# A signal of its own for the router weights, and three expert loads moved ahead of the last head loads in a two-layer transformer on eight cores

## The chip, the cores and the metric

The kernel runs as one launch on the eight cores of one Trainium2 chip. Each core has TensorE (PE), VectorE (DVE), ScalarE (ACT), GpSimd (POOL) and SyncE (SP), which here issues the loads and stores. The metric is the device time in microseconds of the slowest core. Cores 0 to 3 lie on one die and cores 4 to 7 on the other.

## The reference

One sequence of 2048 tokens of width 256 goes through two layers. Both read a layer-normed input and add an attention and a feed-forward part to the residual:

```python
xn = _layernorm(x, axis=-1)
x = x + _L0_attn_ref(xn, ...) + _L0_ffn_ref(xn, ...)
xn = _layernorm(x, axis=-1)
x = x + _L1_attn_ref(xn, ...) + _L1_ffn_ref(xn, ...)
```

Layer 0 is a linear attention and a gated feed-forward with 2:4 sparsity. Layer 1, in which the change lies, is this:

```python
q = (x @ Wq + bq).reshape(b, h, t, dh)           # h = 16, dh = 128
k = (x @ Wk + bk).reshape(b, t, h, dh).transpose(0, 2, 3, 1)
v = (x @ Wv + bv).reshape(b, t, h, dh).transpose(0, 2, 1, 3)
weights = jax.nn.softmax(einsum('bhtd,bhds->bhts', q, k) * scale + mask)
out = einsum('bhts,bhsd->bhtd', weights, v) ... @ Wo + bo

scores = jax.nn.softmax(xt @ Wg.T, axis=-1)      # 16 experts, 4 groups
# the best 2 groups, in them the best 4 experts, their scores as weights
h = silu(einsum('td,eid->eti', xt, W1)) * einsum('td,eid->eti', xt, W3)
y = einsum('etd,te->td', einsum('eti,edi->etd', h, W2), combine)
z = silu(xt @ Ws1.T) * (xt @ Ws3.T) @ Ws2.T      # shared experts
```

## The kernel before, in words

Every core computes all of layer 0. In layer 1 a core owns one token in eight. Every 32-bit matmul is done in three products of a rounded part and a remainder (names ending in h and l), so each weight is first "split": ScalarE copies it into the rounded part (`weights_hi`, line 1581) and another engine subtracts that from the original to get the remainder (GpSimd at line 1673; VectorE at line 1849 for load 2 alone).

Layer 1 is in `attention_and_outputs`. Its order on TensorE is as follows.

- Attention runs in N = 17 steps of up to 2048 score columns (`steps`, `STEP_SECS`). In step i TensorE computes scores of step i + 1 (line 1366), transposes the softmax of step i (`turn`, line 1387) and multiplies it with the normed tokens (`values`, line 1397). The softmax of a step lies in `pr[i % 2]`, one half of the 32 KB buffer `qp`. Each finished block of transposes adds one to `pT_ps`, four per step (TC = 4).
- In step 0, between the scores of step 1 and the first transposes, stand the router's matmuls (`logits`, line 1416). They need `wg` split: ScalarE at line 1607, VectorE at line 1811. Their bank of PSUM is that of the second block of transposes, which therefore waits for VectorE's copy of the logits.
- During the last step, i = 16, TensorE begins the value heads (`head`, line 1442), 16 in all, and then the output projection (`output_weights`, line 1456), head after head.
- Then come 25 expert units of 128 hidden rows (`up`, line 1478, and four units later `down`, line 1488).

SP issues the loads in the order in which its program is written, and each entry waits for its own condition. First stand `wg`, `bv`, `bo1`, `perm` and `tie` (lines 1306 to 1310), where all but `perm` add 16 to the one semaphore `b_in`. ScalarE waits for 64 of it ahead of line 1607, GpSimd ahead of its addition of `bo1` to `resid` (line 1665), VectorE ahead of the use of `tie` in step 3.

Then come the weight loads (`weights_in(k)`, line 1322): k = 0 to 3 are quarters of `wv`, 4 to 7 quarters of `wo1`, 8 to 32 the expert units. They go through six staging slots; `slot(k)` says which. Slots 0 to 2 lie in `stg`, slots 3 to 5 in `qp`, where the softmax was. Loads up to 7 use slots 0 to 2 only; loads 8, 9 and 10 are the first in slots 3, 4 and 5. A load waits until the load before it in its slot has been split (`w_hi` and `w_lo`). A first load of slots 3 to 5 waits for `pT_ps` to reach N * TC. Loads 0 to 4 stand ahead of the combine table, which the router leaves in DRAM and from which `combine_in(u)` (line 1329) reads rows back. After `combine_in(0)` to `(3)` stand loads 5 to 13, in order, and then for each unit u load 14 + u and `combine_in(u + 4)`; the latter waits for unit u's product (`hc_rdy`).

After the attention, `qp` also holds `sg`, the result of the SiLU, and `y`, the output.

## Time and profile before

| | us |
|---|---|
| time, median of 3 runs | 587.69 (587.11 to 588.44) |
| the profiled execution, its own time | 588.88 |
| its span, first to last instruction on core 7 | 587.0 |
| spans of the eight cores | 572.5 to 587.0 |
| TensorE busy on core 7 | 555.2 (95%) |
| VectorE, ScalarE, GpSimd busy on core 7 | 340.6, 298.9, 137.6 |

The times of the profile are microseconds from the start of the span of the core that a view shows, so they can be compared between cores only roughly. PE is TensorE's matmuls and PEclk the clock that was granted to it, as a share of full. "[3.12 <-DVE wgl L1811]" behind an instruction says how long its engine was idle ahead of it, and what ended that. SPq is the queue of SP, whose rows show when a load was issued.

### The profile page before, as it was taken

To read this page: it belongs to the slowest core of one execution; us is meant where nothing else is said; L and a number is where in the kernel's file an instruction comes from. 1 tells how busy PE (TensorE), PEld (TensorE's weight loads), DVE (VectorE), ACT (ScalarE), POOL (GpSimd) and SP (SyncE) were. 2 spreads that over 40 slices of the span, in tenths; PEclk is the share of its full clock that TensorE was granted. 3 is DMA by queue.
4 is the path that set the end of the run, shared out by engine and by line. 5 is a ranking of instruction groups with operands and counts; after the bars stand their busy time and mean duration, and the time that the engine had idled before them with its cause. 6 is when DMAs were issued, how large, how long until landed. Compare 5 with 4: busy or idle time off the path is not lost.

```text
span 587.0 us, 9488 instructions; the slowest of 8 cores (572.5 to 587.0 us)
## 1 busy us (share of the span) xinstructions
PE 555.2 (95%) x3664; PEld 501.7 (85%) x3664; DVE 340.6 (58%) x675; ACT 298.9 (51%) x553; POOL 137.6 (23%) x78
## 2 busy tenths in 40 slices
PE   4889999999999989797999999999999999998998
PEld 3678878888889878676999999999989999998997
DVE  4854489798979896744444454444444445314454
ACT  2787743357364573642455444334444445565553
POOL 0148512110020112850011000000000000477883
PEclk9999999999999999887999999999999999999999
DMA  8701021000000000132011000000001000375882
GB/s 205 199 24 49 18 73 37 0 6 1 1 6 1 5 6 4 37 53 81 1 37 37 1 2 0 1 1 2 1 1 38 1 1 1 69 228 152 242 222 78
DMA packets 15854, 28.18 MB, mean 48 GB/s; under 512 B 2481, under 2 KB 9794, under 8 KB 15810
## 3 DMA queue, kind: packets, MB, share of 16 engines
q1 hardware_dynamic: 15810, 27.58, 17.4%
q8 instruction: 29, 0.48, 0.3%
q14 instruction: 15, 0.12, 0.1%
HBM read 27.03 MB, written 0.28 MB: 47 GB/s over the span
## 4 chain that ended last, share of the span: by engine, by line
PE 49%; DMA 3%; SPq 1%; ACT 1%; POOL 1%; DVE 1%; issue 0%; DVEq 0%; POOLq 0%
PE ps L1397 17%; PE ps L1366 15%; PE ps L1387 5%; PE ps L1478 5%; PE ps L1488 3%; DMA tie<-in_tie 1%; PE ps L1405 1%; DMA pr<-in_wexp 1%; DMA stg<-in_wo 1%; PE ps L1456 1%; POOL w0l L1673 1%; PE ps L1442 1%; SPq L1329 1%; ACT w0h L1581 1%; PE ps L1416 0%
## 5 line engine op out<-in xcount | busy, mean ns | idle before, releaser
L1680 DVE TENSOR_REDUCE mx<-ps 128x1 f32<-128x1024 f32 (+7 forms) x48 | 42.5, 910 | 105.8 <-PE ps L1366 100.3
L1673 POOL TENSOR_TENSOR w0l<-stg,w0h 128x768 fp32r<-128x768 f32 (+1 forms) x19 | 38.6, 2046 | 241.3 <-ACT w0h L1581 241.3
L1397 PE MATMUL ps<-w0h 128*128 128x256 f32 x272 | 78.2, 288 | 0.0
L1397 PE MATMUL ps<-w0h,w0l 128*128 128x256 f32 x272 | 76.9, 283 | 0.0
L1397 PE MATMUL ps<-w0l,w0h 128*128 128x256 f32 x272 | 76.9, 283 | 0.0
L1554 ACT ACTIVATE w0h<-ps 128x512 fp32r<-128x512 f32 x68 | 37.3, 596 | 64.7 <-PE ps L1387 64.5
L1366 PE MATMUL ps<-xTh,qkh 128*128 128x512 f32 (+2 forms) x158 | 62.0, 392 | 0.5 <-PEq L256 0.5
L1547 ACT ACTIVATE pr<-ps,nb 128x1024 f32<-128x1024 f32 (+7 forms) x48 | 41.1, 863 | 40.4 <-DVE nb L1690 33.5
L1366 PE MATMUL ps<-xTh,qkl 128*128 128x512 f32 (+2 forms) x158 | 58.1, 368 | 0.0
L1366 PE MATMUL ps<-xTl,qkh 128*128 128x512 f32 (+2 forms) x158 | 57.9, 367 | 0.0
L1710 DVE TENSOR_TENSOR w0l<-ps,w0h 128x512 fp32r<-128x512 f32 x68 | 43.9, 684 | 16.2 <-ACT w0h L1554 16.2
L444 PE MATMUL ps<-xTh,w0h 128*128 128x512 f32 x128 | 51.7, 404 | 1.0 <-DVE hh L941 1.0
L1397 PEld LDWEIGHTS ps<-w0h 128*128 128x128 f32 x272 | 52.2, 192 | 0.0
L1397 PEld LDWEIGHTS ps<-w0l,w0h 128*128 128x128 f32 x272 | 52.1, 192 | 0.0
L1397 PEld LDWEIGHTS ps<-w0h,w0l 128*128 128x128 f32 x272 | 52.0, 191 | 0.0
L444 PE MATMUL ps<-xTh,w0l 128*128 128x512 f32 x128 | 50.0, 390 | 0.0
L444 PE MATMUL ps<-xTl,w0h 128*128 128x512 f32 x128 | 50.0, 390 | 0.0
L1387 PE MATMUL ps<-ident,pr 128*128 128x128 f32 x272 | 37.0, 280 | 0.7 <-DVE w0l L1710 0.6
L465 PE MATMUL ps<-w0h,hsh 128*128 128x256 f32 x128 | 36.3, 283 | 0.5 <-DVE hsl L971 0.5
L1387 PEld LDWEIGHTS ps<-ident,pr 128*128 128x128 f32 x272 | 32.5, 144 | 4.6 <-issue 1.5
L465 PE MATMUL ps<-w0h,hsl 128*128 128x256 f32 x128 | 36.2, 283 | 0.0
L465 PE MATMUL ps<-w0l,hsh 128*128 128x256 f32 x128 | 36.2, 283 | 0.0
(248 smaller groups left out, 1473.9 us busy)
## 6 DMA issues: line engine op xcount, KB each, us to landing
pr<-in_wexp SPq DMA_DIRECT2D x13, 384.0 KB, 6.7
stg<-in_wexp SPq DMA_DIRECT2D x12, 384.0 KB, 5.2
stg<-in_w SPq DMA_DIRECT2D x6, 512.0 KB, 5.1
stg<-in_wk SPq DMA_DIRECT2D x4, 512.0 KB, 4.2
stg<-in_wv SPq DMA_DIRECT2D x4, 512.0 KB, 8.5
stg<-in_wo SPq DMA_DIRECT2D x4, 512.0 KB, 5.2
acc<-in_x SPq DMA_DIRECT2D x3, 512.0 KB, 11.3
cst<-ctab SPq DMA_DIRECT2D x11, 128.0 KB, 4.8
```

The lines of the kernel that those rows point to most:

```text
L444: e = nc.tensor.matmul(ps[:, pair("gu", u) + g, :], w[a][:, o:o + P], x[b][:, k, cols(n)], start=c == 0, stop=c == 5)
L465: e = nc.tensor.matmul(ps[:, t // 2, (t % 2) * D:(t % 2 + 1) * D], hs[a][:, j, t * P:(t + 1) * P], w[b][:, o:o + D], start=s == 0 and t % ...
L1366: e = nc.tensor.matmul(flat(a, a + w), place(qk[x], j, g)[:, k, :], xT[y][:, k, tok:tok + w], start=n == 0, stop=n == 5 and not ends, skip ...
L1387: e = nc.tensor.transpose(ps[:, turned(c), k * P:(k + 1) * P], pr[i % 2][:, t * P:(t + 1) * P], ident[:])
L1397: e = nc.tensor.matmul(ps[:, 6 + u % 2, 0:D], pt[a][:, t, :], w[b][:, token_tile(t - at):token_tile(t - at) + D], start=t == at and k == 0 ...
L1478: e = nc.tensor.matmul(ps[:, bank(u), z * OWN:(z + 1) * OWN], ring[a][u % RING][:, c + k * P:c + (k + 1) * P], xo[b][:, k, :], start=i == ...
L1488: e = nc.tensor.matmul(ps[:, Y + t, 0:D], hp[a][:, u % HSLOTS, t * P:(t + 1) * P], ring[b][u % RING][:, W2:W2 + D], start=False, stop=u == ...
L1547: nc.scalar.activation(pr[i % 2][:, a:b], flat(a, b), ACT.Exp, bias=nb[:, i % 2, k:k + 1], scale=SCALE, accum_out=rs[:, i, x:x + 1]).then_ ...
L1554: nc.scalar.activation(pth[:, c * TC:(c + 1) * TC, :], ps[:, turned(c), :].rearrange("p (t x) -> p t x", x=P), ACT.Copy).then_inc(pt_hi, 1)
L1673: nc.gpsimd.tensor_tensor(b, staged(k), a.bitcast(F32), ALU.subtract).then_inc(w_lo, 1)
L1680: nc.vector.tensor_reduce(mx[:, i % 2, x:x + 1], flat(a, b), AX.X, ALU.max).then_inc(mx_rdy, 1)
L1710: nc.vector.tensor_tensor(ptl[:, c * TC:(c + 1) * TC, :], ps[:, turned(c), :].rearrange("p (t x) -> p t x", x=P), pth[:, c * TC:(c + 1) * ...
```

## The change

`wg` gets a semaphore of its own, `wg_in`, and ScalarE waits for that one ahead of line 1607. `b_in` now counts three loads, so its waits go to 48, and the first value head waits for it on ScalarE and VectorE, since those read `bv`.

The three staging slots in `qp` get new places: slots 3 and 4 lie in `pr[1]`, which the last step does not use as N is odd, and slot 5 at the start of `pr[0]`. The first loads of slots 3 and 4 wait for `pT_ps` to reach (N - 1) * TC, that of slot 5 for N * TC as before. `sg` and `y` move to behind slot 5. On SP, loads 8, 9 and 10 now stand ahead of loads 5, 6 and 7; the rest of the order stays.

```diff
@@ -1216,9 +1216,10 @@
     hh, hl = [x[:, 0, 0:HSLOTS, :] for x in (qkh, qkl)]
 
     free = qp[:].rearrange("p k t -> p (k t)")
-    more = free[:, 0:STAGED * UW].rearrange("p (s c) -> p s c", s=STAGED)
-    sg = free[:, STAGED * UW:STAGED * UW + 2 * OWN].rearrange("p (s x) -> p s x", s=2)
-    y = free[:, STAGED * UW + 2 * OWN:STAGED * UW + 2 * OWN + MT * D]
+    assert N % 2 == 1
+    more = [free[:, a:a + UW] for a in (T, T + UW, 0)]
+    sg = free[:, UW:UW + 2 * OWN].rearrange("p (s x) -> p s x", s=2)
+    y = free[:, UW + 2 * OWN:UW + 2 * OWN + MT * D]
 
     e0, e1 = [cst[:, x:x + 2, :].rearrange("p s (a b) -> p s a b", b=E) for x in (0, 2)]
 
@@ -1232,9 +1233,9 @@
     oT, o, xo, hp = (qkh, qkl), (oh, ol), (xoh, xol), (hh, hl)
     w_in = [sem(f"o_w_in{k}") for k in range(2 * STAGED)]
     cw_in = [sem(f"o_cw_in{k}") for k in range(CSLOTS)]
-    (perm_in, yt_rdy, b_in, xo_rdy, w_hi, w_lo, wg_hi, wg_lo, lg_ps, mx_set, rex_rdy, r_v, cb_rdy, cT_set, cT_ps, cT_rdy, ct_out,
+    (perm_in, wg_in, yt_rdy, b_in, xo_rdy, w_hi, w_lo, wg_hi, wg_lo, lg_ps, mx_set, rex_rdy, r_v, cb_rdy, cT_set, cT_ps, cT_rdy, ct_out,
      v_ps, o_hi, o_lo, wo_ps, u_ps, sg_rdy, h_rdy, hc_rdy, h_hi, h_lo, dn_ps, bo_add, y_rdy, stored) = [sem("o_" + s) for s in (
-         "perm_in yt_rdy b_in xo_rdy w_hi w_lo wg_hi wg_lo lg_ps mx_set rex_rdy r_v cb_rdy cT_set cT_ps cT_rdy ct_out "
+         "perm_in wg_in yt_rdy b_in xo_rdy w_hi w_lo wg_hi wg_lo lg_ps mx_set rex_rdy r_v cb_rdy cT_set cT_ps cT_rdy ct_out "
          "v_ps o_hi o_lo wo_ps u_ps sg_rdy h_rdy hc_rdy h_hi h_lo dn_ps bo_add y_rdy stored").split()]
 
     def slot(k):
@@ -1247,7 +1248,7 @@
 
     def staged(k):
         s, n = slot(k), WC if k < 2 * NW else UW
-        return estg[:, s, 0:n] if s < STAGED else more[:, s - STAGED, :]
+        return estg[:, s, 0:n] if s < STAGED else more[s - STAGED]
 
     def split_at(k):
 
@@ -1303,7 +1304,7 @@
     with nc.Block() as block:
         @block.sync
         def _(sp):
-            sp.dma_start(wg[:], d["wg"]).then_inc(b_in, 16)
+            sp.dma_start(wg[:], d["wg"]).then_inc(wg_in, 16)
             sp.dma_start(bv[:], d["bv1"]).then_inc(b_in, 16)
             sp.dma_start(bo1[:], d["bo1"].partition_broadcast(P)).then_inc(b_in, 16)
             sp.dma_start(perm[:], d["perm"]).then_inc(perm_in, 16)
@@ -1316,7 +1317,7 @@
                     sp.wait_ge(w_lo, earlier[-1] + 1)
                 elif slot(k) >= STAGED:
 
-                    sp.wait_ge(pT_ps, N * TC)
+                    sp.wait_ge(pT_ps, (N if slot(k) == 2 * STAGED - 1 else N - 1) * TC)
                 src = (d["wv"][:, k * WC:(k + 1) * WC] if k < NW else d["wo1"][:, (k - NW) * WC:(k - NW + 1) * WC] if k < 2 * NW
                        else d["wexp"][:, k - 2 * NW, :])
                 sp.dma_start(staged(k), src).then_inc(w_in[slot(k)], 16)
@@ -1336,7 +1337,11 @@
             sp.wait_ge(ct_out, 16)
             for u in range(CSLOTS):
                 combine_in(u)
-            for k in range(STAGED + EARLY, 2 * NW + 2 * STAGED):
+            for k in range(2 * NW, 2 * NW + STAGED):
+                weights_in(k)
+            for k in range(STAGED + EARLY, 2 * NW):
+                weights_in(k)
+            for k in range(2 * NW + STAGED, 2 * NW + 2 * STAGED):
                 weights_in(k)
             for u in range(NI1):
                 if u + 2 * STAGED < NI1:
@@ -1581,6 +1586,8 @@
                 nc.scalar.activation(split_at(k)[0], staged(k), ACT.Copy).then_inc(w_hi, 1)
 
             def head_hi(h):
+                if h == 0:
+                    act.wait_ge(b_in, 48)
                 act.wait_ge(v_ps, h + 1)
                 nc.scalar.activation(oh[:, h, :], ps[:, head_bank(h), 0:OWN], ACT.Identity, bias=bv[:, h:h + 1]).then_inc(o_hi, 1)
 
@@ -1603,7 +1610,7 @@
                 exp(0, x)
             for i in range(N):
                 if i == 0:
-                    act.wait_ge(b_in, 64)
+                    act.wait_ge(wg_in, 16)
                     nc.scalar.activation(wgh[:], wg[:], ACT.Copy).then_inc(wg_hi, 1)
                 if i == CHOICE:
                     act.wait_ge(mx_set, 3)
@@ -1661,7 +1668,7 @@
                                       b[:].rearrange("p k (t r s) -> p k t r s", r=R, s=CORES)[:, :, :, :, 0].bitcast(F32)).then_inc(xo_rdy, 1)
             nc.gpsimd.memset(cb[:, :, E:E + 1], 1.0)
             nc.gpsimd.memset(cT32[:], 0.0).then_inc(cT_set, 1)
-            pool.wait_ge(b_in, 64)
+            pool.wait_ge(b_in, 48)
             nc.gpsimd.tensor_tensor(resid[:], resid[:], bo1[:].unsqueeze(1).broadcast_to([P, MT, D]), ALU.add).then_inc(bo_add, 1)
             for k in range(LOADS):
                 if k == EARLY:
@@ -1748,7 +1755,7 @@
                 nc.vector.tensor_tensor(c1[:], col, row, ALU.is_equal).then_inc(r_v, 1)
 
             def group_ties():
-                dve.wait_ge(b_in, 64)
+                dve.wait_ge(b_in, 48)
                 dve.wait_ge(r_v, 6)
                 nc.vector.tensor_tensor(c1[:], c1[:], tie[:, 0:G, 0:G].unsqueeze(1).broadcast_to([P, MT, G, G]), ALU.mult).then_inc(r_v, 1)
                 dve.wait_ge(r_v, 7)
@@ -1793,6 +1800,8 @@
                 nc.vector.tensor_copy(cT32[:, :, 0:E + 1], cb[:]).then_inc(cb_rdy, 1)
 
             def head_lo(h):
+                if h == 0:
+                    dve.wait_ge(b_in, 48)
                 dve.wait_ge(o_hi, h + 1)
                 nc.vector.scalar_tensor_tensor(ol[:, h, :], ps[:, head_bank(h), 0:OWN], bv[:, h:h + 1], oh[:, h, :].bitcast(F32),
                                                ALU.add, ALU.subtract).then_inc(o_lo, 1)
```

## Rows read from the trace of the kernel before

**Rows 1.** The list of cores: span and mean granted clock.
```profile
core 3: 584.9 us, clock 0.979
...
core 5: 572.5 us, clock 0.997
...
core 7: 587.0 us, clock 0.985
```

**Rows 2.** Two lines of cores 5, 7, 3: count, ns min/median/max, first to last start us.
```profile
L1366 PE MATMUL ps<-xTh,qkh x158: 278/395/481, 253.2 to 475.6; 128*128 128x512 f32 x110, 128*128 128x256 f32 x32, 128*128 128x384 f32 x16
L1442 PE MATMUL ps<-qkh,w0h x32: 282/284/367, 485.3 to 502.7; 128*128 128x256 f32 x32
...
L1366 PE MATMUL ps<-xTh,qkh x158: 277/390/775, 256.6 to 484.6; 128*128 128x512 f32 x110, 128*128 128x256 f32 x32, 128*128 128x384 f32 x16
L1442 PE MATMUL ps<-qkh,w0h x32: 282/284/367, 494.2 to 511.6; 128*128 128x256 f32 x32
...
L1366 PE MATMUL ps<-xTh,qkh x158: 277/395/775, 259.3 to 486.3; 128*128 128x512 f32 x110, 128*128 128x256 f32 x32, 128*128 128x384 f32 x16
L1442 PE MATMUL ps<-qkh,w0h x32: 282/284/369, 496.0 to 513.4; 128*128 128x256 f32 x32
```

**Rows 3.** Chain of waits of core 7, attention's start: start us, us, what.
```profile
258.92 7.21 DMA tie<-in_tie
...
266.16 0.24 ACT wgh L1607
...
266.42 1.10 DVE wgl L1811
```

**Rows 4.** TensorE's timeline on core 7, the first router matmul.
```profile
267.66 0.25 PE L1416 MATMUL ps<-wgh,xoh 128*128 128x16 f32 x1 [3.12 <-DVE wgl L1811]
```

**Rows 5.** The load of `wg` on core 7.
```profile
DMA to landing us min/median/max: 1.8/1.8/1.8
```

**Rows 6.** Core 7 by stretches: length, busy us of engines, PEclk, DMA share, GB/s.
```profile
268.00:272.00 4.00, 4.00 (x21) 3.90 (x21) 1.75 (x5) 0.84 (x2) 0.00 (x0) 0.52 0.14 57
272.00:276.00 4.00, 4.00 (x17) 3.32 (x16) 1.25 (x5) 1.18 (x3) 0.00 (x0) 0.63 0.00 0
```

**Rows 7.** TensorE's waits on core 5: total, times, longest.
```profile
PE ps L1416 <- DVE wgl L1811: 0.8, 1, 0.8
```

**Rows 8.** SP's timeline on core 7.
```profile
505.20 6.43 SPq L1322 DMA_DIRECT2D stg<-in_wo  x3
511.69 1.67 SPq L1322 DMA_DIRECT2D pr<-in_wexp  x3
```

**Rows 9.** The load issued at 505.20 on core 7, and the chain behind the next.
```profile
stg<-in_wo SPq DMA_DIRECT2D x1, 512.0 KB, 4.2
...
508.96 6.33 DMA stg<-in_wo
...
516.45 2.39 POOL w0l L1673
```

**Rows 10.** TensorE's timeline on core 7, the ninth output head.
```profile
518.98 0.35 PE L1456 MATMUL ps<-w0h,xTh 128*128 128x256 f32 x1 [1.07 <-POOL w0l L1673]
```

**Rows 11.** Core 7, the eighth expert unit: TensorE's timeline and a stretch.
```profile
540.61 0.36 PE L1478 MATMUL ps<-xoh,w0h 128*128 128x256 f32 x1 [2.33 <-ACT w0h L1581]
...
540.00:544.00 4.00, 3.40 (x18) 3.43 (x19) 2.73 (x9) 3.53 (x9) 4.00 (x3) 0.65 0.59 156
```

**Rows 12.** ScalarE's timeline on core 7, end of step 0's last exponential.
```profile
263.61 0.19 ACT L1547 ACTIVATION_READ_ACCUMULATOR pr<-ps,nb 128x1 f32 x1
```

**Rows 13.** VectorE's subtraction on core 2, GpSimd's addition on core 7.
```profile
265.90 0.19 DVE L1811 TENSOR_TENSOR wgl<-wg,wgh 128x32 fp32r<-128x32 f32 x1 [1.39 <-ACT wgh L1607]
...
266.20 1.26 POOL L1665 TENSOR_TENSOR resid<-resid,bo 128x512 f32<-128x512 f32 x1 [7.23 <-DMA tie<-in_tie]
```

**Rows 14.** Core 2 by stretches.
```profile
256.00:260.00 4.00, 2.98 (x8) 2.12 (x9) 0.00 (x0) 1.79 (x3) 2.66 (x5) 0.60 0.14 22
```

**Rows 15.** Loads 6 and 7 of core 5, median us to landing.
```profile
stg<-in_wo SPq DMA_DIRECT2D x2, 512.0 KB, 4.8
```

## The prediction

> **What bounds the kernel now.** The time is that of the slowest of eight cores, so I read each view core by core. The list of cores first [rows 1]: core 7 ends at 587.0 us and core 5, which runs the same program on other tokens, at 572.5. TensorE works 95% of the span, so the question is what the late cores lose that core 5 does not, and whether the change touches it.
>
> Second, two landmarks: the first attention matmul (line 1366) and the first value-head matmul (line 1442) [rows 2]. Core 5 takes 485.3 - 253.2 = 232.1 us for the attention and 572.5 - 485.3 = 87.2 us for all that follows. Core 7 takes 494.2 - 256.6 = 237.6 and 92.8; core 3 takes 496.0 - 259.3 = 236.7 and 88.9, and starts last of the three.
>
> Third, the chain of waits of core 7 at the start of the attention [rows 3]. The load of `tie` is 7.21 us in flight; behind it come ScalarE's copy of `wg` and VectorE's subtraction, and TensorE stands idle 3.12 us ahead of the router's matmuls, from 264.54 to 267.66 [rows 4]. `wg` itself landed 1.8 us after its issue [rows 5]; it is issued four loads ahead of `tie`, so it was there by 260.7 at the latest. Its users wait for 64 on a semaphore that four loads share, so they wait for the last of the four.
>
> Fourth, the clock behind that gap [rows 6]. Having been idle for 3 us, core 7 works from 268 to 276 at a granted clock of 0.52 and 0.63: mostly the lower of the two levels, 1.2 GHz for 2.4. That loses 4 x 0.48 + 4 x 0.37 = 3.4 us of work. The landmarks say the same. Core 5 has a router gap too, of 0.8 us [rows 7], so its attention without one is 232.1 - 0.8 = 231.3. Core 7 takes 237.6 - 3.1 = 234.5 without its gap, 3.2 us more. Gap and clock together cost core 7 237.6 - 231.3 = 6.3 us, and core 3, by the same subtraction, 5.4.
>
> Fifth, the tail of core 7. SP issues the last three loads of the output weights from 505.20 on, and three expert loads of 384 KB right behind them at 511.69 [rows 8]. I number the weight loads as the code does: 0 to 3 are `wv`, 4 to 7 `wo1`, 8 and up the expert units. Load 5 lands in 4.2 us; load 6, issued at 508.96, takes 6.33, and its split ends at 516.45 + 2.39 = 518.84 [rows 9]. TensorE, which wanted it at 517.91, waits 1.07 us [rows 10]. A larger gap, 2.33 us, comes at the eighth expert unit, with a clock of 0.65 behind it [rows 11].
>
> **Part one, the signal of `wg`.** No instruction is added. The waits at head 0 on both engines come over 220 us after those loads have landed and are already met: nothing. ScalarE is free when the exponentials of step 0 end, 263.61 + 0.19 = 263.80 [rows 12]; the copy takes 0.24 [rows 3] and the subtraction 0.19 where nothing runs beside it [rows 13]. With a few hundredths per signal, the router's weights are split at 264.3, before TensorE runs out at 264.54. So the gap goes, and with it, by core 5's example, the low clock. What is late next is VectorE's copy of the logits, which the second block of transposes waits for; it is short and the first block covers it. If that cover failed it would cost a few tenths.
>
> On core 7 the subtraction took 1.10 us, GpSimd's addition to `resid` having started 0.2 us before it for 1.26 us; on core 2 it took 0.19 [rows 3, 13]. The two still meet on a core where `tie` lands just as the exponentials end, and there up to 1.10 - 0.19 = 0.9 us stays. The Trainium skill, GPSIMD Engine Reference, section 8 "Key points", says that GpSimd and VectorE share their SBUF interfaces and contend when a VectorE instruction has two SBUF inputs, as this one has. By that rule a core that overlaps keeps 0.9 us and its sum below is 0.9 higher; without it, 0.
>
> Bounds for the slowest core: from all of 5.4 us gained (attention 231.3) to only the idle part gained and 3.2 us of clock kept (234.5). I take 231.3, since core 5 shows it.
>
> **Part two, the moved loads.** Loads 8 and 9 leave SP when step N-2 has been turned, just ahead of the last score matmuls, which end at 485.0 [rows 2]; load 10 leaves when the last step has been turned, at 494.2. Load 5 leaves at 505.20 as before, since it waits for another split, so the wait placed ahead of it is over 11 us early and holds nothing up; behind it on SP stand only loads 6, 7, 11 to 13, with their own waits. Should load 10's wait come later than that, all of `wo1` would be late by as much. What leaves the crowded stretch from 511.7 on is 3 x 384 = 1152 KB. Load 6 then has only load 7 beside it: between 4.2 us, load 5's time, and 6.33, nothing gained. I take 4.5, being nearer to load 5. It lands at 513.5, and since its split ended 3.55 us after it landed (515.29 to 518.84), it is ready at 517.0, ahead of 517.91. The 1.07 us go. Loads 8 to 10 have landed when GpSimd comes to them, which they had before as well, so nothing more is gained there.
>
> The gap at the eighth unit stays: its load's turn on SP stands behind combine rows that wait for the first unit's product, and that moves along with TensorE. It costs 2.33 + 4 x 0.35 = 3.7, with the end of the low clock about 4.0 us.
>
> **The sum.** Span of a core = start of its attention + 231.3 + 87.2 + what stays. Core 7: 256.6 + 318.5 + 4.0 = 579.1. Core 3: 259.3 + 231.3 + 88.9 = 579.5, with all of its tail kept. The slowest goes from 587.0 to 579.5, 7.5 us less. The profiled execution took 588.88, which is 1.9 over its span and 1.2 over the median of the three runs, 587.69. 588.88 - 7.5 = 581.4; the same saving from the median gives 580.2. Since the slowest core changes from 7 to 3, I forecast 581.0.
>
> **The rivals.** (a) As forecast, 581: chance 0.60.
>
> (b) The clock falls anyway. For it: core 2 worked at 0.60 from 256 to 260 [rows 14], ahead of any router gap, so the join of the two stages can do it too. Against: core 5's clock held. If core 3 keeps 3.2 us, 579.5 + 3.2 + 1.9 = 584.6. Chance 0.17.
>
> (c) The moved loads give nothing, load 6 having been held up by the other cores' loads and not by the three behind it. For it: core 5's loads 6 and 7 took 4.8 us each in the median with its own three right behind [rows 15]. Then core 7 ends at 256.6 + 231.3 + 92.8 = 580.7, time 582.6. Against: the other cores ask for 1152 KB less in that stretch too. Chance 0.14. The Trainium skill, "DMA: Bandwidth & Descriptors", section "Two DMAs through the same engine are not ordered", says that descriptors within one queue of an engine start in order. By that rule loads issued later can't overtake load 6, which is this rival and its 582.6.
>
> (d) No change: the late cores lose elsewhere what they win, because each removed pause moves the low clock to the next short one. 587.7. Chance 0.05.
>
> (e) Slower: the expert units starve. The cores reach line 1442 from 485.3 to 496.0 now; afterwards some 4 to 6 us apart, so their reloads coincide. The place is the eighth unit and the same slot's next turn. One gap of 2.33 us cost 4.0 with its clock. Two more on the slowest core give 581.0 + 8.0 = 589.0. It decides from about 2.3 us more per reload, twice. Against: core 5 ran the whole tail without such a loss while others loaded too. Chance 0.04.
>
> **The numbers.** 0.2% of 587.7 is 1.2 us, about what a measurement of this kernel can tell. (a), (b) and (c) are faster, 0.91; (d) 0.05; (e) 0.04. The range begins where nothing stays: 259.3 + 318.5 = 577.8, as time 579.7, less the 1.2 by which this execution lay over the median, 578.5. It ends at (b) with a microsecond of scatter, 585.5.
>
> **What the profile afterwards would show.** Right: the wait of line 1416 gone, or at most 0.9 us, on every core; granted clock 1.00 from there on; attention 231 to 233 us on every core; two expert loads issued during the last step; loads 6 and 7 landing in under 5.5 us; no gap over 0.3 us at line 1456; the gap of the eighth unit still there on some core. Wrong: a clock under 0.9 with no gap ahead of it (b), loads 6 and 7 still over 6 us (c), new waits at line 1478 on several cores (e).

## The result, and the profile after

| | before | after |
|---|---|---|
| time, median of 14 executions each | 587.12 us | 584.58 us |
| the profiled execution, its own time | 588.88 | 582.95 |
| its span, and the spans of the eight cores | 587.0 (572.5 to 587.0) | 581.2 (573.3 to 581.2) |

The ratio after to before is 0.9955, 95% interval 0.9933 to 0.9977: 2.6 us faster, where 6.7 were forecast. In some executions, whatever the kernel, the cores of one die or of both are granted a lower clock and take longer (one of the 14 after: 624.77 us, its slowest core at 0.87); the ratios, and the medians further down, leave those out. The two profiled executions differ by 5.9 us, but that of before lies 1.8 us above its median of these runs and that of after 1.6 below. A profile of one execution each would have shown more than twice the gain.

The list of cores after (span, mean granted clock) answers to [rows 1]:

```profile
core 0: 581.2 us, clock 0.997
core 1: 579.9 us, clock 0.994
...
core 5: 573.5 us, clock 0.997
...
core 7: 573.3 us, clock 0.997
```

Core 7, the slowest before, is now the fastest. The landmarks, first attention matmul and first value head, on core 0 and then core 7, answer to [rows 2]; the third row is the first up matmul on core 0:

```profile
L1371 PE MATMUL ps<-xTh,qkh x158: 277/395/765, 255.1 to 478.1; 128*128 128x512 f32 x110, 128*128 128x256 f32 x32, 128*128 128x384 f32 x16
L1447 PE MATMUL ps<-qkh,w0h x32: 282/284/366, 487.7 to 505.1; 128*128 128x256 f32 x32
...
L1371 PE MATMUL ps<-xTh,qkh x158: 277/395/481, 253.2 to 475.3; 128*128 128x512 f32 x110, 128*128 128x256 f32 x32, 128*128 128x384 f32 x16
L1447 PE MATMUL ps<-qkh,w0h x32: 281/284/369, 484.9 to 502.3; 128*128 128x256 f32 x32
...
L1483 PE MATMUL ps<-xoh,w0h x100: 277/283/469, 517.0 to 574.2; 128*128 128x256 f32 x100
```

Taken in the same way on every core, in us: the attention, from there to the first up matmul, and the tail from the first up matmul to the end.

| core | attention before | after | head to up before | after | tail before | after |
|---|---|---|---|---|---|---|
| 0 | 234.6 | 232.6 | 33.1 | 29.3 | 59.7 | 64.2 |
| 1 | 233.9 | 233.1 | 30.3 | 29.2 | 57.9 | 63.9 |
| 2 | 232.6 | 231.2 | 30.0 | 29.4 | 57.8 | 61.0 |
| 3 | 236.7 | 231.6 | 29.6 | 30.0 | 59.3 | 57.9 |
| 4 | 238.1 | 231.2 | 29.8 | 29.3 | 58.2 | 64.0 |
| 5 | 232.1 | 232.6 | 29.3 | 29.3 | 57.9 | 58.7 |
| 6 | 234.6 | 231.1 | 30.1 | 29.4 | 58.8 | 61.3 |
| 7 | 237.6 | 231.7 | 30.8 | 29.4 | 62.0 | 59.0 |

The first two stages do what was forecast. The wait for the router's weights, 3.12 us on core 7 [rows 4], is 0.38 us at most; that is core 1, TensorE's timeline:

```profile
263.36 0.25 PE L1421 MATMUL ps<-wgh,xoh 128*128 128x16 f32 x1 [0.38 <-DVE wgl L1820]
```

The clock behind it, 0.52 and 0.63 of full before [rows 6], stays at the upper level on every core (core 7; length, busy us of engines, PEclk, DMA share, GB/s):

```profile
260.00:264.00 4.00, 3.65 (x27) 3.04 (x26) 2.52 (x6) 1.05 (x4) 1.29 (x1) 1.00 0.82 302
264.00:268.00 4.00, 4.00 (x26) 3.25 (x25) 2.91 (x8) 1.85 (x5) 0.00 (x0) 1.00 0.03 12
268.00:272.00 4.00, 4.00 (x36) 4.00 (x35) 1.21 (x2) 2.92 (x7) 0.00 (x0) 1.00 0.01 4
```

The attention still differs by 2 us between the cores, and that lies ahead of the router: on cores 0, 1 and 5, at 232.6 to 233.1 us, the clock falls where the two layers meet, with no router wait to cause it. Core 5:

```profile
252.00:256.00 4.00, 3.08 (x8) 2.21 (x9) 0.01 (x1) 1.79 (x3) 2.54 (x5) 0.58 0.16 27
```

SyncE issues the expert loads during the last step, and the output weights behind them (core 0; against [rows 8, 9]); loads 5 to 7 take 4.7 us in the median there. It is load 7 that gains, not load 6: over the eight cores load 7 takes 4.09 to 6.31 us, where it took 4.95 to 7.05 before, and load 6 has a median of 5.0 us both times.

```profile
477.55 10.77 SPq L1323 DMA_DIRECT2D pr<-in_wexp  x3
498.70 6.41 SPq L1323 DMA_DIRECT2D stg<-in_wo  x3
...
stg<-in_wo SPq DMA_DIRECT2D x3, 512.0 KB, 4.7
```

The last column of the table takes it back. The tail was at its floor of 57.9 us or near it on most cores and now is up to 6.3 us over it. TensorE's waits in the experts, core 0 after:

```profile
531.98 0.36 PE L1483 MATMUL ps<-xoh,w0h 128*128 128x256 f32 x1 [1.74 <-issue]
534.88 0.35 PE L1483 MATMUL ps<-xoh,w0h 128*128 128x256 f32 x1 [0.52 <-ACT w0h L1586]
544.88 0.36 PE L1483 MATMUL ps<-xoh,w0h 128*128 128x256 f32 x1 [1.14 <-issue]
```

"issue" says that the profile saw nothing awaited, but the timelines of ScalarE and GpSimd do: a unit's split begins late, since its load is late, and its second half ends at 530.08 + 1.80 = 531.88, 0.10 us ahead of that matmul.

```profile
529.16 0.84 ACT L1586 ACTIVATE w0h<-pr 128x768 fp32r<-128x768 f32 x1 [5.55 <-DMA pr<-in_wexp]
...
530.08 1.80 POOL L1680 TENSOR_TENSOR w0l<-pr,w0h 128x768 fp32r<-128x768 f32 x1 [3.87 <-ACT w0h L1586]
```

This is load 15, the 8th unit's, issued at 521.12 right behind `combine_in(4)`. What SyncE issued from 520.2 to 521.5 on core 0 after (KB each, us to landing), and in the same place, 528.6 to 529.9, on core 0 before:

```profile
pr<-in_wexp SPq DMA_DIRECT2D x1, 384.0 KB, 8.0
cst<-ctab SPq DMA_DIRECT2D x1, 112.0 KB, 6.9
cst<-ctab SPq DMA_DIRECT2D x1, 16.0 KB, 1.5
```

```profile
pr<-in_wexp SPq DMA_DIRECT2D x1, 384.0 KB, 5.6
cst<-ctab SPq DMA_DIRECT2D x1, 112.0 KB, 3.7
```

A load that lands 2.4 us later could be short of bandwidth. It is not: in those microseconds the DMA engines of core 0 are all but idle, a share of 0.07, against 0.64 before.

```profile
521.00:525.00 4.00, 4.00 (x32) 3.90 (x32) 2.77 (x8) 2.51 (x6) 4.00 (x3) 1.00 0.07 24
```

```profile
529.40:533.40 4.00, 4.00 (x33) 3.89 (x32) 2.79 (x8) 2.53 (x6) 4.00 (x3) 1.00 0.64 106
```

The `combine_in` rows are odd transfers: every one of their 1 KB packets reads the same 1 KB row of the table in DRAM, once for each partition.

### The profile page after: what moved, and what is told of

Read it like the earlier page. It is cut to its first block, busy times and chain, and to the rows that moved or that the text cites. A ratio compares the mean times of both kernels' runs of the same rounds, so it can differ in the third digit from the quotient of the medians.

```text
span 581.2 us, 9490 instructions; the slowest of 8 cores (573.3 to 581.2 us)
## 1 busy us (share of the span) xinstructions
PE 550.1 (95%) x3664; PEld 495.5 (85%) x3664; DVE 339.4 (58%) x675; ACT 298.5 (51%) x553; POOL 137.7 (24%) x78
## 4 chain that ended last, share of the span: by engine, by line
PE 53%; DMA 1%; issue 1%; SPq 1%; ACT 0%; DVE 0%; DVEq 0%; ACTq 0%
PE ps L1402 17%; PE ps L1371 17%; PE ps L1483 5%; PE ps L1392 5%; PE ps L1493 3%; PE ps L1447 2%; PE ps L1461 2%; DMA stg<-in_wexp 1%; PE ps L1410 1%; SPq L1330 0%; PE ps L1378 0%; ACT w0h L1586 0%; PE ps L1421 0%; DVE w0l L1717 0%; ACT w0h L1559 0%
## 5 line engine op out<-in xcount | busy, mean ns | idle before, releaser
L1680 POOL TENSOR_TENSOR w0l<-stg,w0h 128x768 fp32r<-128x768 f32 (+1 forms) x19 | 38.7, 2053 | 234.6 <-ACT w0h L1586 234.6
L1371 PE MATMUL ps<-xTh,qkl 128*128 128x512 f32 (+2 forms) x158 | 58.1, 368 | 0.0
L1371 PE MATMUL ps<-xTl,qkh 128*128 128x512 f32 (+2 forms) x158 | 57.9, 367 | 0.0
L1392 PE MATMUL ps<-ident,pr 128*128 128x128 f32 x272 | 35.7, 273 | 0.7 <-DVE w0l L1717 0.6
L1371 PEld LDWEIGHTS ps<-xTh,qkh 128*128 128x128 f32 x158 | 30.4, 192 | 5.9 <-issue 2.8
```

What stands on the lines that cost most here:

```text
L1371: e = nc.tensor.matmul(flat(a, a + w), place(qk[x], j, g)[:, k, :], xT[y][:, k, tok:tok + w], start=n == 0, stop=n == 5 and not ends, skip ...
L1392: e = nc.tensor.transpose(ps[:, turned(c), k * P:(k + 1) * P], pr[i % 2][:, t * P:(t + 1) * P], ident[:])
L1680: nc.gpsimd.tensor_tensor(b, staged(k), a.bitcast(F32), ALU.subtract).then_inc(w_lo, 1)
```

## The experiments

Each kernel ran beside the kernel before on the same chip. Where one execution alone could be compared, its time stands in place of a ratio; e1 to e8 have few executions each, and wide intervals. "Tail" is as in the table above; "late" counts cores on which the first packet of load 15 (expert load number 8) came over 1.6 us after its issue; elsewhere it takes 1.0 to 1.5. In e3, e6, e8 to e11 and e13 to e17 load 15 is issued ahead of the rows, and other loads' packets are under way, so there 0 stands for a landing within 6 us. e4 and e5 leave work out, so their output is another: e4 loads half the columns of the later units, e5 weights the later units with the rows that are there.

| kernel | ratio | 95% interval | tails | late |
|---|---|---|---|---|
| the change, first measurement | 0.9955 | 0.9933 to 0.9977 | 57.9 to 64.2 | 4 |
| e7: the change again | 0.9952 | 0.9883 to 1.0022 | 57.9 to 63.5 | 4 |
| e1: signal alone | 0.9991 | 0.9904 to 1.0078 | 57.9 to 65.4 | 3 |
| e2: moved loads alone | 0.9989 | 0.9917 to 1.0060 | 57.9 to 58.8 | 0 |
| e4: half the bytes | none | 580.18 us, one execution | 57.8 to 59.7 | 3 |
| e6: reloads one unit ahead | none | 581.86 us, one execution | 57.9 to 60.6 | 0 |
| e3, e8: reloads three ahead | 0.9939; 0.9888 | 0.9881 to 0.9997; 0.9832 to 0.9944 | 57.9 to 61.6 | 0 |
| e5: no later rows | none | 579.48 us, one execution | 57.9 to 58.4 | 0 |
| e9: rows from ScalarE | 0.9927 | 0.9898 to 0.9956 | 57.8 to 63.4 | 0 |
| e10: e9 and three ahead | 0.9967 | 0.9931 to 1.0003 | 57.9 to 65.4 | 0 |
| e11: before, three ahead | 0.9988 | 0.9963 to 1.0014 | 57.8 to 60.9 | 0 |
| e12: rows from 16 copies | 0.9893 | 0.9854 to 0.9932 | 58.0 to 59.5 | 0 |
| e18: 128 copies | 1.0512 | 1.0485 to 1.0539 | 57.9 | 0 |
| e13, e17: 16 copies, three ahead | 0.9864; 0.9871 | 0.9824 to 0.9903; 0.9839 to 0.9904 | 57.8 to 58.1 | 0 |
| e14: those two, neither part | 0.9970 | 0.9948 to 0.9991 | 57.8 to 58.5 | 0 |
| e15: those two, signal | 0.9899 | 0.9871 to 0.9926 | 57.9 to 58.0 | 0 |
| e16: those two, moved loads | 0.9954 | 0.9937 to 0.9972 | 57.8 to 58.2 | 0 |

### Which part brings the late load

e1 keeps the first part of the diff (the semaphore `wg_in`), e2 the second (slots, order).

> The kernel before with the router weights' own semaphore and nothing else. Theory A (the cores, once in step, ask for their expert reloads together and slow each other): the gap at the router goes on every core and attention takes 231 to 233 us; the cores reach the expert units within some 5 us of each other, the loads of the eighth and ninth unit (15 and 16) take 7 to 9 us on several cores against 5.3 to 6.4 before, and several cores wait 0.5 to 2.4 us for them; the last loads of the output weights still take 5 to 7 us and cost up to 2 us of idle. Ratio to the kernel before 0.993 to 0.999. Theory B (the moved loads themselves upset the expert units): loads 15 and 16 stay at 5.3 to 6.4 us, no new waits, ratio 0.990 to 0.995, better than the whole change.

> The whole change less the signal: the router weights again share their semaphore, the three expert loads stay moved. Theory A: the router gap of 1 to 4 us and the low clock behind it are back on most cores and spread the cores again (8 to 11 us at the first expert unit); loads 6 and 7 take 4 to 5.2 us, no idle over 0.5 us at the output weights; loads 15 and 16 are back at 5.3 to 6.5 us and the waits at the expert units mostly gone. Ratio 0.996 to 1.0. Theory B: the waits of the expert units are there, with loads of 7 to 9 us, as in the whole change; ratio about 1.0 or above.

The stall comes with the signal alone. The attention ends more evenly, the cores enter the experts at 514.7 to 519.2 us, and seven of eight wait: six at the 8th unit, core 6 at the 10th. TensorE's waits of core 5 in e1, from 500 on (total, times, longest), with a tail of 65.4:

```profile
PE ps L1478 <- issue: 3.8, 2, 2.3
PE ps L1478 <- ACT w0h L1581: 1.4, 1, 1.4
```

In e2 the cores enter at 515.1 to 523.6, those of even number some 5 to 8 us after their neighbours, and none waits for over 0.46 us.

### Bytes, order, or the rows

e3 and e8 let SyncE issue each unit's reload three units earlier, e6 one. e4 halves the bytes from the 7th unit on. e5 reads no combine rows behind those of the first four units.

```diff
# e3, e8 (e6: + 1)
-            for k in range(2 * NW + STAGED, 2 * NW + 2 * STAGED):
+            for k in range(2 * NW + STAGED, 2 * NW + 3 * STAGED):
...
-                if u + 2 * STAGED < NI1:
-                    weights_in(2 * NW + u + 2 * STAGED)
+                if u + 3 * STAGED < NI1:
+                    weights_in(2 * NW + u + 3 * STAGED)
# e4
-                sp.dma_start(staged(k), src).then_inc(w_in[slot(k)], 16)
+                n = UW // 2 if k >= 2 * NW + 2 * STAGED else WC if k < 2 * NW else UW
+                sp.dma_start(staged(k)[:, 0:n], src[:, 0:n]).then_inc(w_in[slot(k)], 16)
# e5
-                for e, a, b in owners(u):
+                for e, a, b in owners(u) if u < CSLOTS else []:
...
-                dve.wait_ge(cw_in[u % CSLOTS], 16 * combine_loads(u))
+                dve.wait_ge(cw_in[u % CSLOTS], 16 * combine_loads(u % CSLOTS))
```

> The whole change, with the expert reloads issued three units earlier in SP's order: load 15 leaves as soon as its slot is free (about 517 us) and no longer behind the combine rows that wait for the first unit's product (about 521 us). Theory A: the loads still take 6 to 9 us, or more, but are 2 to 4 us earlier against their use, so the waits at the eighth to thirteenth unit go on all cores, the tail from the first expert unit is 58 to 59.5 us on all of them, and the ratio to the kernel before is 0.988 to 0.992. If bandwidth and not the time of issue is the limit, the same waits come back some units later and the ratio stays 0.994 to 0.997.

> The whole change, but from the seventh expert unit on only the first half of each unit's weight columns is loaded (the second half of a slot keeps what an earlier load left, so the output of those units is another). Same issues, same waits, half the bytes. Theory A: with half the traffic the reloads take 3.5 to 5 us, no waits at the expert units, the tail is 57.9 to 58.5 us on every core, ratio 0.986 to 0.991. If the latency of a load comes from something else than traffic (the issue, the semaphores), the loads stay at 5.5 to 9 us and the waits stay.

> The whole change, with the combine rows read from DRAM only for the first four units; the later units use the rows that are there, so the output differs in the weight of each expert. Theory A (the first combine rows that a core issues in the expert part, 1 KB packets from one table row, hold up the load queued behind them when the partner core of its pair issued its own a moment before): with no such rows the load of the 8th unit shows its first packet 1.0 us after its issue on every core and lands in 4 to 5 us, no wait of over 0.4 us at an up matmul, every core 57.9 from its first up matmul to its end, slowest span 576 to 578, ratio to before 0.986 to 0.991. Theory B (the cores in step compete for the weights themselves, the rows are bystanders): the first packet still comes 2.5 to 4.6 us late on three or four cores, waits of 0.5 to 2.4 us stay, slowest span 579 to 582, ratio 0.993 to 0.998.

> The whole change, with each reload of a unit one unit earlier in the order of SyncE's queue, so that the 8th unit's load stands ahead of the first combine rows of the expert part and the 9th unit's behind them. Theory A: the 8th unit's load is prompt (first packet +1.0 us), the 9th unit's takes the stall of 2.5 to 4.6 us but is issued some 3 us ahead of its need more than before, so waits shrink below 0.7 us; tails 57.9 to 59.5, slowest span 577 to 580, ratio 0.988 to 0.994. Theory B: the waits move by one unit and keep their sum of 3 to 6 us on the worst core; tails up to 64, ratio 0.993 to 0.998.

> The changed kernel once more, beside the two others and on the same chip as they. Theory A and B alike: ratio to before 0.993 to 0.998, tails 58 to 64 us, with the late first packet of the 8th unit's load on one core of most pairs, and the stalled core is the one whose partner issued its first rows less than 2.5 us before it. If no core shows the late packet although partners are within 2.5 us of each other, the pairing is wrong.

> The whole change with the reloads three units earlier, once more, for a comparison with the changed kernel on one chip. Both theories allow it to be better than the changed kernel; expected 0.5% below it (ratio to before 0.987 to 0.993) if the stall is what the change gave back, with tails of 57.9 to 60.6; equal to it within 0.2% if the stall of the profiles is not what the runs without a profile lose.

e4: load 15 has 192 KB instead of 384 and still takes 6.9 to 7.8 us on three cores, each with a wait of about 1.5 us. The bytes are not the cause. e5: with no rows in the way it lands in 3.1 to 3.6 us on all eight cores and TensorE has no wait in the experts that the profile lists (spans of cores 2 to 7: 572.8 to 576.8). Core 4 of e5, loads issued from 517.5 to 521:

```profile
pr<-in_wexp SPq DMA_DIRECT2D x2, 384.0 KB, 3.6
stg<-in_wexp SPq DMA_DIRECT2D x1, 384.0 KB, 4.3
```

So it is the rows. Reordering helps in part: load 15 no longer stands behind them, but later loads take 7 to 11 us and some cores still wait, up to 3.7 us over the floor. e7 repeats the pattern on cores 1, 3, 4 and 6 instead of 0, 2, 4 and 6, so it is no trait of particular cores.

### Another queue for the rows

```diff
# e9, on ScalarE; removed from SyncE's loop. e10 has the e3 edit as well
             def hidden_hi(u):
                 act.wait_ge(hc_rdy, u + 1)
+                if u + CSLOTS < NI1:
+                    for e, a, b in owners(u + CSLOTS):
+                        act.dma_start(cst[a:b, u % CSLOTS, :], ctab[e].partition_broadcast(b - a)).then_inc(cw_in[u % CSLOTS], 16)
```

> The whole change, with the combine rows of the fifth unit on issued from ScalarE's queue (at the place where ScalarE has waited for the same signal anyway), so that no reload stands behind them in SyncE's queue; the rows themselves, their number and their time stay as they were. Theory A1 (the reload is late because it stands behind the trickling rows in one queue): the 8th unit's load shows its first packet 1.0 us after its issue on every core, lands within 5.5 us, no wait of over 0.5 us at the 8th unit, tails 57.9 to 59, slowest span 577 to 579, ratio to before 0.986 to 0.992. Theory A2 (the rows hold up the DMA engines whatever queue they come from): first packets of the 8th unit's load still 2.5 to 4.6 us late on three or four cores, tails up to 64, ratio 0.993 to 0.998.

> Both mends at once: the reloads three units earlier in SyncE's queue and the rows from ScalarE's. Theory A1: at least as good as either alone, no waits at all, every tail 57.9 to 58.5, slowest span 576.5 to 578, ratio to before 0.985 to 0.990. Theory A2: like the three-units-earlier kernel, ratio 0.989 to 0.994, tails to 61.

> The kernel before, with nothing but its reloads three units earlier in SyncE's queue. It had no wait at its 8th unit, so if the reordering only takes back what the cores in step lose, it is worth nothing here: ratio 0.997 to 1.003, tails 57.9 to 59, the waits at the output matmuls for the output weights as before. If it gains by itself (some other wait), 0.988 to 0.994, and then the change would add little to it.

Theory A1 fell. Load 15 is prompt, since SyncE, free of the waits for the rows, issues it about 3 us before them; but the loads that share the time with the rows are as late as ever. Core 5 of e9, issued from 519 to 536, tail 63.4:

```profile
stg<-in_wexp SPq DMA_DIRECT2D x4, 384.0 KB, 9.2
pr<-in_wexp SPq DMA_DIRECT2D x3, 384.0 KB, 10.3
cst<-ctab ACTq DMA_DIRECT2D x2, 112.0 KB, 7.9
```

What holds up the loads is not the queue. e10, which adds the earlier reloads, came out worse than both theories allowed (0.9967, tails to 65.4); nothing here says why. The Trainium skill, "DMA: Bandwidth & Descriptors", section "Issuing engines are not separate DMA queues", says that DMAs run on the same 16 DMA engines whichever engine started them, and interleave; these rows agree, as the loads of SyncE's queue take 9.2 and 10.3 us beside rows from ScalarE's. e11 shows the reordering to be worth nothing measurable where the cores are apart.

### One row read 128 times, or small packets as such

```diff
# e12 (e13: with the e3 edit)
-    ctab = nc.dram_tensor("ctab", (E + 1, OWN), F32, kind="Internal").ap()
+    ctab = nc.dram_tensor("ctab", (E + 1, COPIES, OWN), F32, kind="Internal").ap()      # COPIES = 16
...
-            sp.dma_start(ctab, cT[0:E + 1, :]).then_inc(ct_out, 16)
+            sp.dma_start(ctab, cT[0:E + 1, :].unsqueeze(1).broadcast_to([E + 1, COPIES, OWN])).then_inc(ct_out, 16)
...
-                    sp.dma_start(cst[a:b, u % CSLOTS, :], ctab[e].partition_broadcast(b - a)).then_inc(cw_in[u % CSLOTS], 16)
+                    n = (b - a) // COPIES
+                    sp.dma_start(cst[a:b, u % CSLOTS, :], ctab[e].unsqueeze(0).broadcast_to([n, COPIES, OWN])).then_inc(cw_in[u % CSLOTS], 16)
# e18: COPIES is 128, and a row load reads ctab[e, a:b, :]
```

> The whole change, with the table of combine rows written to DRAM in 16 copies side by side and each row load reading them in turn; as many packets of 1 KB and as many loads as before. Theory A3 (the rows trickle since 128 packets read one and the same row): the first row loads of the expert part land in 2.5 to 3.5 us instead of 3.5 to 8, the 8th unit's load is prompt on every core, no wait at the up matmuls, tails 57.9 to 58.5, slowest span 576.5 to 578, ratio to before 0.985 to 0.990. Theory A4 (it is the number of small packets, wherever they read): nothing changes, late first packets of 2.5 to 4.6 us on three or four cores, tails to 64, ratio 0.993 to 0.998.

> The 16 copies with the reloads three units earlier. Theory A3: no waits, tails 57.9 to 58, ratio 0.985 to 0.990, later loads 4 to 6 us instead of 7 to 10. Theory A4: like the three-units-earlier kernel, 0.989 to 0.994, tails to 61, later loads 7 to 10 us.

> The whole change in its own order of loads, with the table in 128 copies, one for each partition, so that every packet of a row load reads a place of its own and the packets are spread over the DMA engines as before (over 750 packets of 4 bytes in the expert part of core 0, as against 816 before and 548 with 16 copies). Theory A3 (reading one row 128 times is what makes the row loads trickle): the rows issued ahead of the 8th unit's load land in 2 to 3.5 us, that load shows its first packet within 1.5 us and lands within 5 us on every core, tails 57.9 to 59.5, ratio to before 0.986 to 0.992. Theory A5 (the spread over the engines is what mended it): the stall is back, first packets 2.5 to 4.6 us late on three or four cores, the rows take 3.5 to 8 us, tails to 64, ratio 0.993 to 0.998.

With 16 copies, load 15 shows its first packet 1.0 to 1.2 us after its issue on all eight cores. Core 0 of e12, issued from 520.9 to 522.4, and the stretch from the issue of load 15 on, where the engines' share is 0.66 and not 0.07:

```profile
pr<-in_wexp SPq DMA_DIRECT2D x1, 384.0 KB, 3.5
...
522.00:526.00 4.00, 4.00 (x32) 3.89 (x31) 2.26 (x7) 2.52 (x6) 4.00 (x3) 1.00 0.66 156
```

Two misses of theory A3: e12 keeps waits of up to 1.1 us at its last units (tails to 59.5), and in e13 and e17 the later loads still take up to 9.3 us, where 4 to 6 were expected; issued three units ahead, they hold nothing up.

The pattern of e12 also spreads the packets otherwise over the engines: in the experts core 0 has 564 packets of 4 bytes, the signals of the transfers' ends, where the change has 864. e18 keeps the plain pattern (848) and changes only the place read. The rows and load 15 of core 0:

```profile
pr<-in_wexp SPq DMA_DIRECT2D x1, 384.0 KB, 3.7
cst<-ctab SPq DMA_DIRECT2D x1, 112.0 KB, 2.0
```

The 112 KB row load takes 2.0 us, after 6.9 in the change and 3.7 before; all eight tails are 57.9. Theory A3 stands: it is the reading of one row. e18 alone would leave a doubt, since in three of its four pairs of neighbouring cores the first rows are issued 2.2 to 3.2 us apart, and pairs that far apart stall little or not at all (see "What stays open"). But its cores 4 and 5 are 1.8 us apart, and two pairs of e12 0.4 and 1.0 us, as near as those that stalled, and none of these stalls: first packets after 1.0 to 1.2 us. As a kernel e18 is useless, and my expectation of its time was wrong, because the 2.2 MB table takes so long to write that loads 5 to 10 behind it come late. TensorE, core 0:

```profile
542.09 0.55 PE L1461 MATMUL ps<-w0h,xTh 128*128 128x256 f32 x1 [34.37 <-DVE xTl L1806]
```

The line named is not the cause; SyncE issues no weight load between 305.3 and 529.0, where the change issues load 8 at 477.6: its wait for the table stands in between, and the engines moved 24 to 28 GB/s while the table was written.

### What the two parts are worth without the stall

e14 to e17 have the 16 copies and the three units' lead in common, and neither part of the change, the signal, the moved loads, both.

> The kernel before with the two mends (16 copies of the table, reloads three units ahead) and neither part of the change. Theory P (the parts are worth what was forecast, the row stall took it back): the mends give little here, since the cores of before were apart; tails 57.9 on every core, but starts of the experts spread from 514 to 525 by the low clock; ratio to before 0.995 to 1.000. Theory Q (the mends do most of it and the parts are worth little): 0.986 to 0.992, near to the kernel with everything.

> The two mends and the signal alone. Theory P: starts of the experts 514 to 519 on every core, a wait of up to 1.2 us at the output matmuls on some cores, slowest span 577 to 579, ratio 0.987 to 0.991, so 0.7 to 1.0% from the neither-part kernel. Theory Q: within 0.3% of the neither-part kernel.

> The two mends and the moved loads alone. Theory P: starts of the experts still spread to 523 or 524 by the router wait and the low clock, no wait at the output matmuls, tails 57.9; ratio 0.993 to 0.998, some 0.2% better than the neither-part kernel. Theory Q: within 0.2% of both others.

> The two mends and both parts, once more, beside the three others. Theory P: slowest span 575.5 to 577.5, ratio 0.984 to 0.988, 1.0 to 1.2% below the neither-part kernel, which is the forecast's 7.5 us or more. Theory Q: within 0.4% of the neither-part kernel.

Theory P holds. From neither part to both the ratio falls from 0.9970 to 0.9871, 1.0%; the medians of e14, e15, e16 and e17 are 583.9, 579.6, 583.2 and 578.5 us, 5.4 us between the ends. The signal gives 4.3 of it, the moved loads 0.7 without the signal and 1.1 with it. The signal's share is clear; the two differences for the moved loads are smaller than the intervals of the ratios (0.2 to 0.3%, 1 to 2 us). Core 3 of e14, which has 2.70 us of router wait, and core 0 of e17, whose end was that kernel's last and whose subtraction ran beside GpSimd's addition:

```profile
267.62 0.25 PE L1418 MATMUL ps<-wgh,xoh 128*128 128x16 f32 x1 [2.70 <-DVE wgl L1813]
...
268.00:272.00 4.00, 4.00 (x21) 3.81 (x22) 2.05 (x6) 1.20 (x2) 0.00 (x0) 0.58 0.08 33
```

```profile
core 0: 577.1 us, clock 0.985
core 1: 575.0 us, clock 0.988
...
263.60 1.18 DVE L1822 TENSOR_TENSOR wgl<-wg,wgh 128x32 fp32r<-128x32 f32 x1 [1.39 <-ACT wgh L1616]
...
263.46 1.28 POOL L1674 TENSOR_TENSOR resid<-resid,bo 128x512 f32<-128x512 f32 x1 [4.83 <-DMA tie<-in_tie]
...
264.93 0.25 PE L1423 MATMUL ps<-wgh,xoh 128*128 128x16 f32 x1 [0.76 <-DVE wgl L1822]
...
268.00:272.00 4.00, 4.00 (x18) 3.28 (x17) 1.61 (x5) 1.35 (x3) 0.00 (x0) 0.69 0.05 20
```

e13 and e17, one kernel measured twice, are the fastest of all: 578.7 and 578.5 us in the median, 1.3% below the kernel before and 0.8% below the change (0.9871 / 0.9955 = 0.992).

The low clock behind that wait of 0.76 us is not a rule. Core 3 of e15 waits 0.80 us and core 6 of e15 0.76, and both keep the upper level; so does core 5 before, with 0.8 us. Core 3 of e15:

```profile
265.32 0.25 PE L1418 MATMUL ps<-wgh,xoh 128*128 128x16 f32 x1 [0.80 <-DVE wgl L1817]
...
264.00:268.00 4.00, 3.20 (x25) 2.68 (x24) 2.97 (x7) 0.66 (x2) 1.12 (x1) 1.00 0.96 307
268.00:272.00 4.00, 4.00 (x26) 3.29 (x25) 3.10 (x8) 1.84 (x5) 0.00 (x0) 1.00 0.12 43
```

### What stays open: the pair of cores

Within a pair (0 and 1, 2 and 3, 4 and 5, 6 and 7) only one core stalls, the one whose first rows in the experts were issued later. Over the six profiles of before, the change, e1, e2, e4 and e7, 24 pairs, by how much later that was (each core's time counts from its own start, so roughly):

| issued later than the partner by | pairs | first packet of load 15, later core | earlier core |
|---|---|---|---|
| 0.0 to 2.1 us | 10 | +3.2 to +4.6 us | +1.0 to +1.1 us |
| 2.4 to 2.7 us | 4 | +1.8 to +3.7 | +1.0 to +1.5 |
| 3.2 to 10.3 us | 10 | +1.0 to +1.5 | +1.0 to +1.2 |

That would be why the change met it: before, the cores of a pair were over 3 us apart, and the signal brought them together. But it is a pattern seen, not an experiment: no kernel held the cores of a pair apart and left all else as it was.

## Why the prediction was wrong

**The signal.** Right in mechanism. The wait went on every core (at most 0.38 us), the clock behind it stayed up, and the attention takes 231.1 to 233.1 us where I took 231.3. The 0.9 us that I named as left over where the two engines meet is real: in e17 the subtraction takes 1.18 us on core 0 instead of 0.19, a gap of 0.76 follows, and a clock of 0.88 and 0.69 around and behind it, which I had not priced and which costs 4 x 0.12 + 4 x 0.31 = 1.7 us more. The rule of the Trainium skill that I cited there, GPSIMD Engine Reference, "Key points", agrees with this row. Rival (b) had a part in it too, at the place that it named: on cores 0, 1 and 5 the low clock at the join of the layers is most of what leaves the attention 1.5 to 2.0 us over the 231.1 of the best core.

**The moved loads.** They are issued during the last step, and the wait at the output heads is gone but for 0.51 us on core 3. The load that they had held up is load 7 rather than load 6, on which the sum laid it: with the expert loads right behind it, load 7 takes 5.5 to 7.5 us on the eight cores of e15, without them 4.5 to 5.7 in e17, and load 6 has a median of 4.3 and 4.4. In e15 TensorE waits up to 1.75 us at the output heads, in e17 0.53. So rival (c) is out: loads issued later did slow an earlier one of the same queue. The rule of the Trainium skill that I cited for it, "DMA: Bandwidth & Descriptors", section "Two DMAs through the same engine are not ordered", that descriptors of one queue start in order, was no ground for it: load 7 is issued first and takes longer all the same. What the part is worth, 0.7 to 1.1 us by the medians of e14 to e17, is not clear of the noise.

**The step that failed** is the tail. The sum gave every core core 5's 87.2 us from the first value head to the end, with at most 4.0 added, on the ground that the gap at the eighth unit "moves along with TensorE". It moved, and grew. The change takes 93.5 on core 0, 581.2 - 487.7, so 6.3 us stay where the sum allowed 4.0, and 5.9 and 6.1 on cores 1 and 4. The cause is not the wait for the rows' turn but the rows themselves, up to 128 reads of one and the same row of DRAM, whose own time I had put at nothing. Rival (e) named the place, the eighth unit of cores in step, and got a chance of 0.04 because "core 5 ran the whole tail without such a loss". By the table of pairs core 5 was the wrong witness: in the profile of before it issued its first rows of the expert part 10.3 us ahead of its partner. Rival (e) was also wrong in its means: what delays a reload is not the other reloads but the rows ahead of it.

The price of it: the mended pair e17 is 0.9871, the change 0.9955, so the stall and the smaller waits with it cost the change 0.84%, 4.9 us (two chips, with the intervals of the table); in the kernel before the same mend gives 0.3%, 1.8 us. The difference, 3.1 us, is what the change gave back, an estimate that these intervals leave uncertain by 2 to 3 us.

**The size of the sum.** Without the stall the parts give 5.4 us, where the sum had 7.5 and the forecast 6.7. With the 3.1 given back, that is the whole miss, 6.7 against 2.6, within the noise. The sum set the slowest core of one execution, which lay 1.8 us above the median, against the forecast. Core 3's late start of 259.3 stood in the new sum too, while in the profile after no core starts later than 257.3. On core 0 of the change the early start (255.1) hides part of the long tail: 255.1 + 232.6 + 93.5 = 581.2, close to my 579.5 by two errors of opposite sign, which is luck.

## What to carry to other kernels

Before a change makes cores finish a stage more evenly, look for what they will do at the same moment afterwards, and take as a witness a core whose neighbour is already in step with it. A late load over idle DMA engines is not short of bandwidth; look at the transfers ahead of it, whichever queue they are in. A row broadcast from DRAM to many partitions again and again is better read from several copies: here 16 copies and an earlier issue of the loads were worth 0.8% on top of the change, more than the change itself (0.45%), and 0.3% on the kernel before.

## What the runs showed of the hardware

- 112 packets of 1 KB that all read one DRAM row took 3.2 to 7.0 us to land in the kernels before and after; with a place of its own for each, 2.0 and 2.1 us (cores 0 and 4 of e18). While they trickled on core 0 of the change, the engines moved 24 GB/s at a share of 0.07, and a load behind them showed its first packet 4.5 us after its issue instead of 1.0 to 1.5.
- Issuing them from another engine's queue changed nothing in that: 7.9 us for 112 KB in e9.
- A load of 512 KB took 5.5 to 7.5 us with three loads issued right behind it in its queue (load 7 in e15) and 4.5 to 5.7 without them (e17).
- A router wait of 2.70 us was followed by a granted clock of 0.58 in a stretch of 4 us (core 3 of e14), one of 0.76 by 0.69 (core 0 of e17), but others of 0.76 and 0.80 (e15), and 0.38 (core 1 after), by no fall. And the clock fell to 0.58 and 0.66 at the join of the layers (cores 5 and 1 after), ahead of any router wait.
